# One block from the quantised projection to the end of the state space part, and masks of the row maxima moved to VectorE

**Profiler page.** The page is one execution under the profiler, slowest core; times in us unless marked ns, Lnnn a source line. Parts: engine busy times, 40 slices in busy tenths (PEclk is TensorE's granted clock), DMA queues, the critical chain, the costliest instruction groups (busy, mean ns, idle before and its releaser), DMA issues. The chain is left out here.

```text
span 870.2 us, 11854 instructions; the slowest of 8 cores (864.6 to 870.2 us)
## 1 busy us (share of the span) xinstructions
PE 710.6 (82%) x4227; PEld 259.2 (30%) x4227; DVE 562.0 (65%) x1149; ACT 525.6 (60%) x577; POOL 93.1 (11%) x144
## 2 busy tenths in 40 slices
PE   2699899999999999995258676766448889999897
PEld 1232233322333232221123222212043423443335
DVE  4246448776776676677773999999856285760123
ACT  0197789888998899882214998879303404445210
POOL 1600001010100110121110000000023450000001
PEclk9789899999999999998559899899578958999889
DMA  5421511111111111000510000000001690000000
GB/s 139 78 59 50 159 59 52 54 57 42 58 39 49 47 54 43 1 1 1 165 45 2 0 1 0 1 0 2 0 5 55 180 195 2 2 2 2 1 0 24
DMA packets 43320, 37.49 MB, mean 43 GB/s; under 512 B 15112, under 2 KB 41096, under 8 KB 43236
## 3 DMA queue, kind: packets, MB, share of 16 engines
q1 hardware_dynamic: 40836, 34.20, 14.0%
q10 hardware_dynamic: 1648, 1.64, 0.7%
q0 software_dynamic: 768, 0.79, 0.4%
HBM read 19.13 MB, written 4.51 MB: 27 GB/s over the span
## 5 line engine op out<-in xcount | busy, mean ns | idle before, releaser
L1295 ACT ACTIVATE b_E<-b_psS,itau 128x1024 f32<-128x1024 f32 (+1 forms) x320 | 304.6, 1042 | 36.3 <-PE b_psS L1196 29.0
L1196 PE MATMUL b_psS<-b_Q,b_K 98*128 98x512 f16 (+3 forms) x768 | 170.3, 337 | 13.8 <-issue 5.9
L1218 PE MATMUL b_psO<-b_E,b_vx 128*9 128x512 f32 (+3 forms) x1536 | 161.9, 496 | 0.4 <-DVE b_E L1355 0.2
L1196 PEld LDWEIGHTS b_psS<-b_Q,b_K 98*128 98x128 f16 x768 | 58.5, 99 | 165.4 <-ACT b_E L1295 81.6
L1355 DVE TENSOR_TENSOR b_E<-b_E,visible 128x256 f32<-128x256 f32 (+1 forms) x160 | 78.8, 526 | 35.7 <-ACT b_E L1295 35.2
L1858 PE MATMUL p_psZ<-Bp,ident_bf 128*128 128x512 bf16 x192 | 61.7, 436 | 40.7 <-DVE p_u L1949 36.7
L2548 ACT ACTIVATE ao_E<-ao_psS 128x1024 f32<-128x1024 f32 (+2 forms) x48 | 42.3, 883 | 66.5 <-PE ao_psS L2484 66.5
L1969 DVE TENSOR_TENSOR_SCAN p_st<-p_st,p_sq 128x1024 f32<-128x1024 f32 x32 | 73.1, 2284 | 1.2 <-ACT p_sq L1910 1.2
L2562 DVE TENSOR_REDUCE ao_mx<-ao_psM 128x1 f32<-128x512 f32 (+1 forms) x80 | 54.2, 690 | 24.0 <-PE ao_psM L2499 15.1
L168 POOL TENSOR_SCALAR b_rstd<-b_stats 128x4 f32<-128x4 f32 (+1 forms) x26 | 11.9, 457 | 355.0 <-DVE b_stats L161 355.0
L1872 PE MATMUL p_psY<-p_st,p_ones 128*32 128x512 f32 x128 | 36.7, 701 | 12.2 <-DVE p_st L1976 12.2
(11 more groups left out here) (271 smaller groups left out, 946.7 us busy)
## 6 DMA issues: line engine op xcount, KB each, us to landing
b_Q<-b_qp SPq DMA_DIRECT2D x364, 32.0 KB
x<-in_x SPq DMA_DIRECT2D x3, 1024.0 KB, 6.8
b_K<-k SPq DMA_DIRECT2D x21, 128.0 KB
k<-p_k_parts SPq DMA_DIRECT2D x4, 384.0 KB, 3.0
x<-k SPq DMA_DIRECT2D x6, 192.0 KB
v<-p_vx ACTq DMA_DIRECT2D x2, 544.0 KB, 4.8
ao_V<-v SPq DMA_DIRECT2D x4, 272.0 KB, 5.4
x<-in_x SPq DMA_DIRECT2D x2, 512.0 KB, 5.5
```

The lines of the kernel that those rows point to most:

```text
L1196: last = pe.matmul(out[:, h, :], K[0:ROWS, b % 2, g, kt * P:(kt + 1) * P], Q[0:ROWS, qc, g * HG + h0 + h, q0:CH], start=True, stop=not diag)
L1218: last = pe.matmul(psO[s % 2][row:row + M, q0:CH], v, e[:, h, :], start=kt == 0, stop=kt == (qc + 1) * TPC - 1)
L1295: act.activation(view(E[t % E_RING], B_JOBS[t]), view(slot(("scores", t)), B_JOBS[t]), ACT.Exp, scale=c.itau[:, 2:3]).then_inc(e_ready, 1)
```

**Timings so far.**

| what | value |
|---|---|
| median of 3 runs | 874.47 us (872.4 to 875.92) |
| the profiled execution's own time | 872.1 us |
| its span, on the slowest core | 870.2 us (cores 864.6 to 870.2) |
| busy TensorE / VectorE / ScalarE | 710.6 / 562.0 / 525.6 us |
| scan of one head (VectorE, 32 times) | 2284 ns |
| product with C (VectorE, 32 times) | 1219 ns |
| step size (VectorE, 32 times) | 1197 ns |
| first block's last gate ends | 470.6 us (started 469.91) |
| first scan starts / last product with C ends | about 482.0 / 625.7 us |
| maxima: VectorE reductions in 80 instructions | 54.2 us |

**Computes.**

```python
# x: (4, 1024, 256); four parts, each x = x + layernorm(part(layernorm(x)))
def quantised_linear(x, weight):            # part 2: scale to e4m3, product, bf16
    return ((q8(x) @ q8(weight).T) * (sx * sw)).astype(bfloat16)

def state_space(x, Wx, Wg, bg, Wo, A, Dp):  # part 3: 32 heads, 128 states
    B, C, bias = split(x @ Wx, (128, 128, 32))
    gate = sigmoid(x @ Wg + bg)
    delta = softplus(bias[..., :, None] + B[..., None, :])
    # over time: h = exp(delta * A) * h + delta * delta
    y = einsum('blhn,bln->blh', h, C)
    return ((y[..., None] + xg * Dp).reshape(x.shape) * gate) @ Wo

def attention(x, ...):                      # part 4: 16 heads of 16, causal
    scores = where(causal, q @ k.T / 4, lowest)
    return softmax(scores) @ v @ Wo.T       # then a gated MLP
```

**Modification.** The two blocks become one, without the barrier between them. ScalarE now scales the inputs of the quantisation, and TensorE multiplies seven times into an unused PSUM buffer ahead of the first transposition. The constants of the heads are made early. B is no longer split: it is kept in float32 and added to the logits by one float32 identity product in place of three bf16 ones. The products of the gates and their tanh come after the last logits; the block uses the table of exp and log up to there and loads that of tanh once. The gate's 0.5 is folded into the ones and the skip. In the attention, masks are not multiplied in for the maxima: VectorE adds them while it reduces, one instruction per head, and makes a mask tile at the stage's start.

```diff
-            phase_fp8_and_ssm_inputs(c, a, m)
-            c.end_phase()
-            phase_ssm(c, a, m)
-            c.end_phase()
+        phase_fp8_and_ssm(c, a)
+        c.end_phase()
...
@@ ScalarE, inputs of the quantisation @@
+                    act.activation(v[n], c.norm[:, n * TPC * D:(n + 1) * TPC * D], ACT.Copy, scale=c.xscale[:, 1:2]).then_inc(v_ok, 1)
...
-                    dve.tensor_scalar(v[:, :], c.norm[:, n * TPC * D:(n + 1) * TPC * D], c.xscale[:, 1:2], None, ALU.mult).then_inc(step_ok, 1)
...
@@ TensorE, logits of a head @@
-                        for e in range(3):
-                            pe.matmul(psZ[Z[q]][:, ch, :], c.identb[:, :], m["Bp"][e][:, cols], start=e == 0, stop=False)
-                        last = pe.matmul(psZ[Z[q]][:, ch, :], pick_head, m["dp"][:, cols], start=False, stop=True)
+                        pe.matmul(z[:, ch, :], c.ident[:, :], B32[:, chunk(ch)], start=True, stop=False)
...
+                        last = pe.matmul(z[:, ch, :], chosen, dp[:, chunk(ch)], start=False, stop=True)
...
@@ TensorE, order @@
+                pe.wait_ge(o16_ok, CPB)
+                pe.wait_ge(x_ok, 1)
+                for _ in range(WARM_UP):
+                    pe.matmul(psO[:, 0, :], c.ident[:, :], wg[:, :, :].rearrange("p k n -> p (k n)"), start=True, stop=True)
                 turn(0)
-                projections(0)
+                step_inputs(0)
+                read_out_rows(0)
                 turn(1)
-                gates(0)
-                projections(1)
-                gates(1)
+                step_inputs(1)
+                pe.wait_ge(const_ok, 4)
+                logits(0)
+                logits(1)
+                read_out_rows(1)
+                logits(2)
+                logits(3)
+                for q in range(SH):
+                    if q + 4 < SH:
+                        logits(q + 4)
+                    if q % 2 == 0 and q > 0:
+                        read(q - 1)
+                    if q >= SH - 2:
+                        gates(q - (SH - 2))
+                read(SH - 1)
...
@@ ScalarE, order @@
                 keep_turned(0)
-                keep_projections(0)
+                keep_inputs(0)
+                keep_rows(0)
                 keep_turned(1)
-                tanh(0)
-                keep_projections(1)
-                tanh(1)
+                keep_inputs(1)
+                act.wait_ge(w_in, 32)
+                for q in range(3):
+                    exps(q)
+                    if q == 1:
+                        keep_rows(1)
+                    logs(q)
+                    if q == 1:
+                        decays(0)
+                        squares(0)
+                exps(3)
...
+                act.preload_act_table_set("exp_and_others")
+                act.wait_ge(bias_ok, 1)
+                for n in range(CPB):
+                    tanh(n)
...
@@ VectorE @@
+                def add_skip(f):
+                    dve.wait_ge(read_ok, (f + 1) * 16)
+                    for ch in range(CPB):
+                        last = dve.scalar_tensor_tensor(out=spare[f][:, chunk(ch)], in0=xT(ch, f), scalar=skip[:, 1, f:f + 1],
+                                                        in1=psY[:, ch, :], op0=ALU.mult, op1=ALU.add)
+                    last.then_inc(y_taken, 1)
+
+                def gate(f):
+                    dve.wait_ge(y_taken, f + 1)
+                    dve.wait_ge(tanh_ok, CPB)
+                    for ch in range(CPB):
+                        cols = ds((ch * KD + f) * CH, CH)
+                        dve.scalar_tensor_tensor(out=c.norm[:, cols], in0=c.norm[:, cols], scalar=1.0, in1=spare[f][:, chunk(ch)], op0=ALU.add, op1=ALU.mult)
...
+                    if q == SKIP_AT:
+                        add_skip(0)
...
                 gate(0)
+                add_skip(1)
                 gate(1)
...
@@ attention: TensorE, then VectorE @@
-                                         K[n][0:MR, half, h0 + h, 0:keys], start=True, stop=not masked)
-                        if masked:
-                            last = pe.matmul(psM[t % 2][:, (h + 1) * keys - 2 * P:(h + 1) * keys], c.identb[:, :],
-                                             c.own_masks[:, 1, 2 * (s % 2):2 * (s % 2) + 2, :].rearrange("p m k -> p (m k)"), start=False, stop=True)
+                                         K[n][0:MR, half, h0 + h, 0:keys], start=True, stop=True)
...
+                        if diagonal:
+                            for h in range(heads):
+                                last = dve.tensor_tensor_reduce(masked[next(spares) % 6][:, 0:keys], psM[t % 2][:, h * keys:(h + 1) * keys], hidden[:, s % 2, CH - keys:CH],
+                                                                1.0, MASKED, ALU.add, ALU.max, mx[n % 2][:, half, h0 + h, s:s + 1])
+                        else:
+                            last = dve.tensor_reduce(out=mx[n % 2][:, half, h0:h0 + heads, s],
```

More of the change, by code:

```diff
@@ L1 @@
+import itertools
 from contextlib import ExitStack
@@ L1516, in _, with phase_fp8_and_ssm, head_of @@
             dve.reciprocal(c.xscale[:, 1:2], c.xscale[:, 0:1])
-def phase_fp8_and_ssm_inputs(c, a, m):
+def phase_fp8_and_ssm(c, a):
     nc = c.nc
-    with ExitStack() as ctx:
-        oscale = sbuf(nc, ctx, "p4_oscale", [P, 1])
[L1525 to L1529, removed]
+    NZ, NU, RQ = 3, 5, 2
+    SKIP_AT, GATES_IN, WARM_UP = 17, (2, 0), 7
+    HALF = TPC * D // 2
+    def head_of(q):
+        return (q // 16) * 16 + 4 * (q % 4) + (q // 4) % 4
+    with ExitStack() as ctx:
+        wx, wg, bg = c.wx, c.wg, c.bg
+        B32 = sbuf(nc, ctx, "p4_B32", [P, S])
+        CT = sbuf(nc, ctx, "p4_CT", [P, S])
+        dp = sbuf(nc, ctx, "p4_dp", [3 * SH, S], BF16)
+        dm = sbuf(nc, ctx, "p4_dm", [SH, CH], BF16)
+        u = [sbuf(nc, ctx, f"p4_u{i}", [P, S]) for i in range(NU)]
+        st = [sbuf(nc, ctx, f"p4_st{i}", [P, S]) for i in range(NU)]
+        sq = [sbuf(nc, ctx, f"p4_sq{i}", [P, S]) for i in range(RQ)]
+        AT = sbuf(nc, ctx, "p4_AT", [P, SH])
+        skip = sbuf(nc, ctx, "p4_skip", [P, 2, KD])
+        pick = sbuf(nc, ctx, "p4_pick", [3 * SH, 2, SH])
+        sel = sbuf(nc, ctx, "p4_sel", [3 * SH, SH], BF16)
+        ones = sbuf(nc, ctx, "p4_ones", [P, 4, 4 * SHD])
+        oscale = sbuf(nc, ctx, "p4_oscale", [P, 1])
         sums = sbuf(nc, ctx, "p4_sums", [P, 2 * CPB, TPC, 6])
@@ L1560, in xT, with chunk, whole @@
         def xT(n, k):
-            return m["xT"][:, n * KD * CH + k * CH:n * KD * CH + (k + 1) * CH]
+            return c.attn[:, n * KD * CH + k * CH:n * KD * CH + (k + 1) * CH]
+        def chunk(n):
+            return slice(n * CH, (n + 1) * CH)
+        def whole(z):
+            return z[:, :, :].rearrange("p c t -> p (c t)")
         with nc.Block() as block:
@@ L1625, in project, with step_inputs @@
                     for k in range(KD):
-                        last = pe.matmul(ps[:, :], wx[:, k, lo:hi], xT(n, k), start=k == 0, stop=k == KD - 1)
+                        last = pe.matmul(ps, wx[:, k, lo:hi], xT(n, k), start=k == 0, stop=k == KD - 1)
                     last.then_inc(ok, 1)
[L1629 to L1632, removed]
+                def step_inputs(n):
+                    project(n, psD, 2 * N, 2 * N + SH, left, dl_ok)
+                    project(n, psB, 0, N, b_kept, b_ok)
@@ L1633, in projections, with read_out_rows @@
+                def read_out_rows(n):
                     project(n, psC, N, 2 * N, c_kept, c_ok)
                 def gates(n):
[L1637 to L1640, removed]
+                    pe.wait_ge(d_ok, SH - 2 + n)
                     for f in range(KD):
                         for k in range(KD):
-                            last = pe.matmul(psO[:, f, :], wg[:, k, f * P:(f + 1) * P], xT(n, k), start=k == 0, stop=k == KD - 1)
+                            last = pe.matmul(psZ[GATES_IN[n]][:, f, :], wg[:, k, f * P:(f + 1) * P], xT(n, k), start=k == 0, stop=k == KD - 1)
@@ L1644, in gates, with logits @@
                     last.then_inc(gates_ok, 1)
+                def logits(q):
+                    z = psZ[q % NZ]
+                    if q == 0:
+                        pe.wait_ge(xT_ok, CPB)
+                    if q == 2:
+                        pe.wait_ge(c_kept, CPB)
+                        pe.wait_ge(left, CPB)
+                    if q >= NZ:
+                        pe.wait_ge(d_ok, q - NZ + 1)
+                    chosen = sel[:, head_of(q):head_of(q) + 1].broadcast_to([3 * SH, P])
+                    for ch in range(CPB):
+                        if q == 0:
+                            pe.wait_ge(b_kept, ch + 1)
+                        pe.matmul(z[:, ch, :], c.ident[:, :], B32[:, chunk(ch)], start=True, stop=False)
+                        if q == 0:
+                            pe.wait_ge(dp_ok, ch + 1)
+                        last = pe.matmul(z[:, ch, :], chosen, dp[:, chunk(ch)], start=False, stop=True)
+                    last.then_inc(z_ok, 1)
```

(129 more changed lines are left out.)

211 lines of the change are left out of this document (32 added, 179 removed).

**Effect.** The edit saved 1.4% of the run time.

The changed kernel takes 860.25 us (median of 4 runs, 860.0 to 865.12) against 873.56 us for the kernel before in its 4 runs: a ratio of 0.9857, with a 95% interval of 0.983 to 0.9884, or 13.3 us less.

The account below looks back on a forecast made before the run. VectorE was taken to bound the kernel in the heads' loop, busy for 40.00 of 40 us. The terms -11.5 - 1.3 + 4 - 2 - 4 gave -15, so 860 us; range 851 to 869.

Parts of the forecast that it names:

- VectorE bounds the loop, and TensorE has room for the float32 product: Heads' loop: float32 product adds TensorE 0.3 to 0.45 us a head on about 3.4, under VectorE's 4.7, off the path.
- The start of the loop: Between the kept second chunk and the first exp: exp near 463 instead of 475.78, 1 us given back; sum -11.5 us.
- The warm-up is even: Block's start: warm-up costs the first transposition some 3 us, but projections run at full clock; taken as even.
- 1.3 us of gating leaves VectorE in the loop: Inside the heads' loop: VectorE loses 1.3 us of gating work, counted as -1.3 us.
- The end of the loop: Gate products precede the last sum over states; they and the tanh end some 4 us later, +4 us.
- The output projection: After the loop's end: the clock is then up for the output projection, -2 us.
- The attention's masks: Attention, mostly limited by TensorE: 64 mask products go, worth 6.8 us, of which the ramp keeps some; -4 us.
- The way to a slower kernel: Heads' loop: logits at half clock for half of it, 0.5 us over VectorE's 4.7 for 32 heads; 882 us; slower 0.04.

**Why the prediction was right, and the steps that were off.**

The forecast of 860 us (851 to 869) met 860.25 us. The main cause of the gain is that the loop over the heads starts 10.8 us earlier in the block: between the last transposed inputs and the first exp lay gate products and tanh, the split of B, a barrier, constants and a table load, and of these 18.5 us 6.1 are left. With gates, barrier, split, constants and table load all put back, the time from the second chunk's copy to the first scan rose from 13.6 to between 22.9 and 24.5 us, against 24.8 in the kernel before. The change of the masks gives another 4.6 us; 3.7 us are given back at the loop's end.

- **VectorE bounds the loop, and TensorE has room for the float32 product.** Right. VectorE is busy for 40.00 of 40 us before and after, while TensorE goes from 28.6 to 32.3. The loop took 142.2 us with B in float32 and just as long with B in three bf16 parts. In the timeline float32 instructions follow each other every 0.43 us at full clock, two to a product, and bf16 ones of the same 512 columns every 0.216 us: 0.86 against 0.65 us. So a head's logits cost 2.16 instead of 1.73 us, the upper end of the 0.3 to 0.45 us forecast. The Trainium skill ("FP8 and Floating Point Precision", TensorE Precision Notes) says that true FP32 takes four passes through the array; this trace agrees, 0.86 us being four times 0.216.
- **The start of the loop: -11.5 us forecast, -10.8 measured.** Right in place and nearly in size. The forecast had the first exp 12.8 us earlier and 1 us lost between it and the first scan, because a projection of C now lies there. That makes -11.8, not -11.5. Measured are 12.3 us earlier (18.4 to 6.1 us after the copy) and 1.0 us lost; another 0.4 us went ahead of the copy. What the forecast left standing there, 3.8 us of products, 2 us of copy and split and a head's logits of 2.2 us, makes 8.0 us one behind the other and not the 5.7 that it used; in the trace they overlap and take 6.1 us. It gave no size to the parts that go. From the copy to the first scan, putting back gate products and tanh cost 5.7 us, the barrier 2.3 us (4.0 on three cores), and the split of B, with the logits waiting for it, 5.3 us (6.1 to 6.4 on five cores). All of them together, with the constants and the table load behind the barrier, cost 9.3 us on five cores and 10.7 to 10.9 us on three.
- **The clock at the first logits.** The forecast had no term for it; it happened to be inside the start as read from the trace of before, which is luck. With all parts put back TensorE stands still for 3.4 us ahead of the first logits, with the split alone for 4.3 us, in the kernel before for 4.0 us. Behind that, part of the cores come back at a granted clock of 0.5, that is 1.2 GHz, just for the first logits. Between cores of one execution that made 1.4 to 1.7 us. The kernel before paid it on all cores, with 0.52 over 3 us on one of them. After the change TensorE goes on from the projections into the logits, and the clock stays at 1.00 on all eight. The Trainium skill ("TensorE: Matmul & The Clock Gate", Part 1) says that the gate is throttled by default and that activity releases it. The rows agree on the core where the split alone was put back: 0.50 in the first 4 us of work behind the 4.3 us of rest, 0.71 in the next 3 us (core 0).
- **The warm-up is even.** Right: without the seven products ahead of the first transposition it took 50.3 instead of 50.5 us from the block's start to the first scan. They hold the first transposition back by 3.2 us and let what follows run at full clock. The scaling on ScalarE had no term in the forecast. Without the warm-up the first transposition still came at 24.1 us instead of 22.85 in the kernel before, since VectorE waits for the scaling and makes the constants early. At the copy of the second chunk nothing of this is left (36.7 and 36.5 us); no run puts the scaling back alone.
- **1.3 us of gating leaves VectorE in the loop.** Right: the loop went from 143.53 to 142.22 us.
- **The end of the loop: +4 us forecast, +3.7 measured.** Right. From the last product with C to the next stage it took 7.3 us before and takes 11.0 now. The gate products hold the last sum over states back by 4.7 us, and the sum takes 1.91 us at a clock of 1.00 in place of 3.62 at 0.50. With the gates back at the start this stretch fell from 11.0 to 7.5 us. So moving the gates gains 5.7 us at one end and costs 3.5 at the other.
- **The output projection, -2 us.** Wrong, nothing came of it: that stage took 59.95 us instead of 59.70. The forecast had the clock still up there. It was up at the last sum (1.00), but TensorE then stood for 4.5 us during three operations of VectorE and the barrier, and came back at 0.50. Its first 16 instructions took 5.91 us, with 5.68 before:
```profile
632.93 5.68 PE L2109 MATMUL p_psO<-wo,norm 128*128 128x256 f32 x16 [3.57 <-PEq L114]
```
- **The attention's masks, -4 us forecast, -4.6 measured.** Right. With the gates, barrier, split and mask products all put back the stage took 114.4 us against 110.0. With only the split and the mask products put back, two cores at a comparable clock took 113.1 and 114.7 us. The mask products put back alone gave no answer: the clock in the attention was 0.74 on all cores. VectorE pays 1.3 us more in all: a masked reduction costs the same 690 ns for 512 keys, and two of 422 ns replace one of 692 where two heads share a tile. How much of that lies on the path no run shows, and that TensorE bounds most of the stage, as forecast, rests on the stage growing when the mask products came back.

The step that failed is the output projection, 2.3 us too much gained; the start gave 0.7 us less too. On the other side the loop's end cost 0.3 us less, the masks gave 0.6 more, and the MLP, which the change doesn't touch, came out 0.9 us shorter. So the stages sum to -13.6 us where -14.8 were forecast, and the kernel before took 873.56 us in the runs compared and not the 874.47 that the forecast started from. That the total came out within 0.3 us is therefore partly luck. The way to a slower kernel, logits at half clock for half of the loop, didn't come about: the granted clock was 0.91 in the same 40 us of both loops.

**What to carry to other kernels.**

When a loop is bound by one engine all through, look at how it is entered: here 18.5 us lay between the last input and the first exp, and 12.3 of them could go without the loop being touched. A precision split on VectorE that only saves TensorE time in such a loop is worth less than nothing if TensorE has room, since the split stands on the path into the loop and the wait for it can also cost the clock. Work moved from the start of a loop to its end must be priced at both ends: the gates netted 2.2 of 5.7 us, because they were put in front of the last sum over states in TensorE's order. And compare two kernels between two events that the edit can't move: with the gates put back, the time from the block's start showed 4.7 us and the time from the last input 5.7, since the clock had come up earlier in the warm-up on most cores.

**What the runs showed of the hardware that was not expected.**

- With gates, barrier and split all put back, TensorE came to the first logits at full clock on five cores and at half clock on three, in one execution. How long it had stood doesn't tell them apart: 3.40 us on core 1 were followed by full clock, 3.44 us on core 2 by half. With the barrier alone, 2.09 us of rest on every core were followed by half clock (0.56 to 0.59) on cores 4, 6 and 7 and by full clock on the other five, and the first exp came 10.1 instead of 8.4 us after the copy of the second chunk. What decides between the two stays open.
- The masking reduction (add and maximum in one instruction, from PSUM and SBUF, with a bf16 result written beside) took 690 ns for 512 elements, as long as the plain maximum of 690 ns that reads PSUM alone. Its result needs a second instruction of 83 ns, so that in a row one starts every 0.71 us in place of 0.67.
